# Expert weights of the second layer read by TensorE from the resident table, at a register's address

## The chip, the cores and the metric

One core of a Trainium2 chip. The metric is device time in microseconds of one execution, and the time quoted for a kernel is the median of its runs.

## What is computed

The reference takes x of 16 x 256 tokens with 128 features. Each token is normalised (xn). One branch is causal attention over xn with 16 heads of 8, low-rank terms on q, k and v and position slopes. The other is a mixture of experts over the same xn: a router picks one of 8 experts for each token, and the sum runs over all experts of a masked input.

```python
for i in range(num_experts):
    mask = (indices == i).astype(x.dtype)[..., None]
    xi = x * mask
    h = jax.nn.relu(xi @ W1[i] + b1[i])
    out = out + (h @ W2[i] + b2[i])
...
x = x + s * g        # s: attention of xn, g: silu of the experts' sum
```

W1[i] is 128 x 512, W2[i] is 512 x 128. All of it is float32.

## The kernel before, in words

Tokens are sorted by expert. Each of the 39 slot tiles holds 128 rows of one expert; a small table on the chip, `tile_expert`, gives the expert's number for each tile. GpSimd scatters the normalised rows into a DRAM buffer in sorted order, the expert stage runs over the 39 tiles, and GpSimd gathers the results back by token. The weights of all eight experts lie in SBUF in `w_all`, a row of 1036 float32 for each expert and partition: 512 of W1, 512 of W2 (four chunks of 128 hidden units), 4 of b1, and 8 that VectorE works out from b1.

Every engine has its own written order of instructions, and semaphores tie them together. The attention is 16 steps, one for each sequence; the expert stage stands between step 4 and step 5 in the order of TensorE, ScalarE, VectorE and SyncE (`attention_steps`, `EXPERTS_AFTER`). So the attention does not go on while the experts run, and TensorE leaves the stage only when all results are copied out of PSUM. Steps 5 to 15 also apply the gate to the gathered rows.

In the stage, for tile t (r = t % 3 is the slot):

- SyncE loads 128 sorted rows (`load_rows`, L379) and stores results (`store_y`, L383).
- TensorE turns the rows (`turn_rows`, L1143); ScalarE copies them out of PSUM (its own `turn_rows`, L610).
- ScalarE's `copy_weights` reads the expert's number into a register (`value_load`, L614) and copies that expert's 1036 columns from `w_all` into one of three slots (L616). It waits until output(t - 3), which read the same slot, is done.
- TensorE's `hidden(t)` (L1150) multiplies four chunks of W1 from the slot with the turned rows into one PSUM bank.
- VectorE's `relu(t)` (L850) makes `hT`, in four instructions, with the two bias columns from the slot.
- TensorE's `output(t)` (L1159) adds four matmuls of `hT` and W2 from the slot. VectorE's `keep_y` (L858) copies the result.

TensorE's order is hidden(t), turn_rows(t + 2), output(t - 1), then the same for t + 1. Tiles 3 to 35 run in a loop of three tiles, `pe.Fori(1, TURNS - 1)`; the first and the last three are written out. `output` begins with two waits, for the relu of its tile and for a free result bank. Each matmul of float32 shows as two records in the trace, so hidden and output are eight records each.

SyncE loads two experts in each of the steps 1 to 4 (`load_expert`, L350), between the stack loads of the attention (L309) and after the rows of maxima (L316). GpSimd's `sum_unselected` multiplies all of W2 with relu(b1), once.

Of the kernel before, what the change touches and what calls it, by code (L numbers as in the profile page):

```python
# [28 lines left out]
ALU = mybir.AluOpType  # L29
ACT = mybir.ActivationFunctionType  # L30
AX = mybir.AxisListType

P = 128
NB, T, D = 16, 256, 128
# [7 lines left out]
E, HID = 8, 512  # L42
VL = BLK + E
NC_H = HID // P
WE = HID + NC_H * D + NC_H
SUM_STEPS = (E * NC_H).bit_length() - 1
WB = WE + 2 * NC_H
SLOT_TILES = (NB * T + E * (P - 1)) // P
EPS = 1e-5
LN_GROUPS = (slice(0, NT // 4), slice(NT // 4, NT // 2), slice(NT // 2, NT))  # L50
# [42 lines left out]
def program(nc, x, w_dense, lora, br, w_experts, const_f32, const_bf16, q_const_rows, k_const_rows, out):  # L93
# [13 lines left out]
    with ctx:  # L107
# [106 lines left out]
        def wait(eng, name, value):  # L214

            if not isinstance(value, int) or value > 0:
                eng.wait_ge(S[name], value)
# [57 lines left out]
        def _(sp):  # L275
# [71 lines left out]
                sp.wait_ge(S[f"qk2_out{r}"], 32 * NB // 2)  # L347

            def load_expert(e):
                sp.dma_start(w_all[:, bass.ds(e, 1), 0:WE].rearrange("p o f -> p (o f)"),  # L350
                             w_experts[bass.ds(e, 1)].rearrange("o p f -> (o p) f")).then_inc(S["experts_in"], 16)

            def store_out(b0, b1):

# [47 lines left out]
        def _(pool):  # L402
# [66 lines left out]
            def sum_unselected():  # L469


                pool.wait_ge(S["crelu"], 1)
                pool.wait_ge(S["scattered"], 16 * NT)
                terms = xn_all[:, 0:E * NC_H, :]
                pool.tensor_tensor(terms.rearrange("p (e c) d -> p e c d", e=E),
                                   w_all[:, :, HID:HID + NC_H * D].rearrange("p e (c d) -> p e c d", c=NC_H),
                                   rb1[:, :, :].unsqueeze(3).to_broadcast([P, E, NC_H, D]), ALU.mult).then_inc(S["c_sum"], 1)
                for n in range(SUM_STEPS):
                    half = E * NC_H >> (n + 1)
                    pool.wait_ge(S["c_sum"], n + 1)  # L480
                    pool.tensor_tensor(terms[:, 0:half, :], terms[:, 0:half, :], terms[:, half:2 * half, :], ALU.add).then_inc(S["c_sum"], 1)
# [34 lines left out]
        def _(act):  # L516
# [88 lines left out]
            def experts():  # L605

                def turn_rows(t, r):
                    act.wait_ge(S["xsT_ps"], t + 1)
                    wait(act, "h_ps", t - 2)
                    act.activation(xsT_slot[:, r, :], bank[6][:, r * P:(r + 1) * P], ACT.Copy).then_inc(S["xsT_done"], 1)  # L610

                def copy_weights(t, r):

                    e = act.value_load(tile_expert[0:1, bass.ds(t, 1)], min_val=0, max_val=E - 1)  # L614
                    wait(act, "y_ps", t - 2)
                    act.activation(w_slot[r], w_all[:, bass.ds(e, 1), :].rearrange("p o f -> p (o f)"), ACT.Copy).then_inc(S["w_done"], 1)  # L616


                turn_rows(0, 0)
                act.wait_ge(S["tile_expert_done"], 1)  # L620
                act.wait_ge(S["bias_done"], 2)
                copy_weights(0, 0)
                turn_rows(1, 1)
                copy_weights(1, 1)

                act.activation(rb1[:, :, :], w_all[:, :, HID + NC_H * D:WE], ACT.Relu).then_inc(S["crelu"], 1)
                turn_rows(2, 2)
                copy_weights(2, 2)
                with act.Fori(1, TURNS) as k:
                    for r in range(3):  # L630
                        turn_rows(k * 3 + r, r)
                        copy_weights(k * 3 + r, r)
                act.wait_ge(S["c_bc_ps"], 1)
                act.activation(c_bc[:, :], bank[7][:, 0:D], ACT.Copy).then_inc(S["c_bc_done"], 1)
# [5 lines left out]
        def _(dve):  # L640
# [205 lines left out]
            def relu(t, r):  # L846
                dve.wait_ge(S["h_ps"], t + 1)
                wait(dve, "y_ps", t - 2)
                for c in range(NC_H):
                    last = dve.tensor_scalar(hT[:, r, c, :], bank[r][:, c * P:(c + 1) * P], w_slot[r][:, WE + c:WE + c + 1],  # L850
                                             w_slot[r][:, WE + NC_H + c:WE + NC_H + c + 1], ALU.max, ALU.add)
                last.then_inc(S["h_done"], 1)

            def keep_y(t, r, turn):
# [4 lines left out]

            def experts():  # L860

                dve.wait_ge(S["experts_in"], 16 * E)
                b1 = w_all[:, :, HID + NC_H * D:WE]
                dve.tensor_scalar(w_all[:, :, WE:WE + NC_H], b1, -1.0, None, ALU.mult).then_inc(S["bias_done"], 1)
                dve.tensor_scalar(w_all[:, :, WE + NC_H:WB], b1, 0.0, None, ALU.min).then_inc(S["bias_done"], 1)
                relu(0, 0)
                for t in (1, 2):
                    relu(t, t)
                    keep_y(t - 1, t - 1, None)
                relu(3, 0)  # L870
                keep_y(2, 2, None)
                for t in (4, 5):
                    relu(t, t - 3)
                    keep_y(t - 1, t - 4, 1)
                with dve.Fori(2, TURNS) as k:
                    relu(k * 3, 0)
                    keep_y(k * 3 - 1, 2, k - 1)
                    for r in (1, 2):
                        relu(k * 3 + r, r)
                        keep_y(k * 3 + r - 1, r - 1, k)  # L880
                keep_y(SLOT_TILES - 1, 2, TURNS - 1)
# [13 lines left out]
        def _(pe):  # L895
# [237 lines left out]
            def experts():  # L1133
                b = EXPERTS_AFTER

                pe.wait_ge(S["max_done"], (b + 3) * NU)
                pe.wait_ge(S["exp_done"], (b + 1) * NU)
                pe.wait_ge(S["s_done"], b)

                def turn_rows(t, r, turn):  # L1140
                    pe.wait_ge(S[f"xs_in{r}"], turn * 16 + 16)
                    wait(pe, "xsT_done", t)
                    pe.transpose(bank[6][:, r * P:(r + 1) * P], xs_slot[:, r, :], ident_f).then_inc(S["xsT_ps"], 1)  # L1143

                def hidden(t, r):
                    pe.wait_ge(S["xsT_done"], t + 1)
                    pe.wait_ge(S["w_done"], t + 1)
                    wait(pe, "h_done", t - 2)
                    for c in range(NC_H):
                        last = pe.matmul(bank[r][:, c * P:(c + 1) * P], w_slot[r][:, c * P:(c + 1) * P],  # L1150
                                         xsT_slot[:, r, :], start=(c == 0),
                                         stop=True, skip_group_check=True)
                    last.then_inc(S["h_ps"], 1)

                def output(t, r):
                    pe.wait_ge(S["h_done"], t + 1)
                    wait(pe, "y_done", t - 2)
                    for c in range(NC_H):
                        last = pe.matmul(bank[3 + r][:, 0:D], hT[:, r, c, :], w_slot[r][:, HID + c * D:HID + (c + 1) * D],  # L1159
                                         start=(c == 0), stop=(c == NC_H - 1))  # L1160
                    last.then_inc(S["y_ps"], 1)
                def add_row():

                    pe.wait_ge(S["c_sum"], 1 + SUM_STEPS)
                    pe.matmul(bank[7][:, 0:D], ones_f, xn_all[:, 0, :], start=True, stop=False)
                    pe.matmul(bank[7][:, 0:D], ones_f[0:E, :], b2_sb, start=False, stop=True).then_inc(S["c_bc_ps"], 1)


                turn_rows(0, 0, 0)
                turn_rows(1, 1, 0)  # L1170
                hidden(0, 0)
                turn_rows(2, 2, 0)

                pe.wait_ge(S["oT_done"], b + 1)
                pe.wait_ge(S["nmaxT_done"], b + 2)
                for t in (1, 2):
                    hidden(t, t)
                    turn_rows(t + 2, t - 1, 1)
                    output(t - 1, t - 1)
                with pe.Fori(1, TURNS - 1) as k:  # L1180
                    for r in range(3):
                        hidden(k * 3 + r, r)
                        turn_rows(k * 3 + r + 2, (r + 2) % 3, k + (r + 2) // 3)
                        output(k * 3 + r - 1, (r + 2) % 3)
                add_row()
                for t in range(SLOT_TILES - 3, SLOT_TILES):
                    hidden(t, t % 3)
                    if t + 2 < SLOT_TILES:
                        turn_rows(t + 2, (t + 2) % 3, (t + 2) // 3)
                    output(t - 1, (t - 1) % 3)  # L1190
                output(SLOT_TILES - 1, 2)
                pe.wait_ge(S["c_bc_done"], 1)
                pe.wait_ge(S["y_done"], SLOT_TILES)
# [81 lines left out]
```

## Time and profile before

| | us |
|---|---|
| median of 3 runs | 382.19 (381.31 to 382.46) |
| the profiled execution | 382.02 |
| its span, first to last instruction | 380.3 |

| engine | busy, us |
|---|---|
| TensorE matmuls (PE) | 324.3 (85% of the span) |
| TensorE weight loads (PEld, beside PE) | 221.5 |
| VectorE (DVE) | 264.7 |
| ScalarE (ACT) | 213.8 |
| GpSimd (POOL) | 169.8 |

How to read it: the span is what the trace covers; the execution's own time is 1.7 us longer. Busy shares are averages over stages with different limits, so each stage is read for itself. PEld is the loading of the operand that stays in the array; it overlaps the matmuls. Register, semaphore and branch instructions do not count as busy; where the trace has them, they carry the engine's name with a q (ACTq). A line number is the line of the kernel above. The ends of matmuls are modelled.

### The profile page before, as it was taken

To read this page: it belongs to the slowest core of one execution; us is meant where nothing else is said; L and a number is where in the kernel's file an instruction comes from. 1 tells how busy PE (TensorE), PEld (TensorE's weight loads), DVE (VectorE), ACT (ScalarE), POOL (GpSimd) and SP (SyncE) were. 2 spreads that over 40 slices of the span, in tenths; PEclk is the share of its full clock that TensorE was granted. 3 is DMA by queue.
4 is the path that set the end of the run, shared out by engine and by line. 5 is a ranking of instruction groups with operands and counts; after the bars stand their busy time and mean duration, and the time that the engine had idled before them with its cause. 6 is when DMAs were issued, how large, how long until landed. Compare 5 with 4: busy or idle time off the path is not lost.

```text
span 380.3 us, 13332 instructions
## 1 busy us (share of the span) xinstructions
PE 324.3 (85%) x5048; PEld 221.5 (58%) x5048; DVE 264.7 (70%) x654; ACT 213.8 (56%) x426; POOL 169.8 (45%) x177
## 2 busy tenths in 40 slices
PE   6873894986799898799999998678899999999993
PEld 2442452644355555599999998344555545555562
DVE  3646465576786686378888886648998888988431
ACT  1324472354466565666666662446677676676871
POOL 2133452545187784296000000368886887613341
PEclk9685798799899999999999999969999999999997
DMA  7999687556376555112222221313332233203210
GB/s 211 186 319 276 197 241 250 159 170 212 113 240 223 177 171 218 39 48 71 69 69 69 69 69 35 115 45 95 112 87 87 86 110 97 86 22 98 81 29 28
DMA packets 55346, 48.29 MB, mean 127 GB/s; under 512 B 4600, under 2 KB 49272, under 8 KB 55296
## 3 DMA queue, kind: packets, MB, share of 16 engines
q1 hardware_dynamic: 52480, 41.29, 36.5%
q0 software_dynamic: 2816, 6.30, 5.3%
q8 instruction: 36, 0.59, 0.6%
q14 instruction: 14, 0.11, 0.1%
HBM read 25.29 MB, written 21.89 MB: 124 GB/s over the span
## 4 chain that ended last, share of the span: by engine, by line
PE 50%; DVE 22%; DMA 10%; SPq 7%; ACT 5%; issue 4%; POOL 1%; ACTq 0%; DVEq 0%; POOLq 0%
DVE row_max L710 10%; PE bank L1150 10%; PE bank L1159 9%; PE bank L1007 8%; PE bank L1054 8%; DMA qk_parts<-w_slots 5%; DVE w_slots L827 5%; SPq L301 3%; PE bank L1015 3%; ACT probs L586 2%; SPq L309 2%; PE bank L1064 2%; DMA k_stack<-qk_parts 2%; PE bank L1086 2%; DMA xn_all<-expert_rows,slot_of 2%
## 5 line engine op out<-in xcount | busy, mean ns | idle before, releaser
L710 DVE TENSOR_REDUCE row_max<-bank 128x2 f32<-128x512 f32 (+3 forms) x176 | 107.4, 628 | 33.4 <-PE bank L984 32.9
L586 ACT ACTIVATE probs<-bank 128x512 f32<-128x512 f32 (+1 forms) x176 | 94.6, 557 | 62.2 <-PE bank L1015 61.4
L1007 PE MATMUL bank<-q_stack,k_stack 64*64 64x64 bf16 (+3 forms) x1024 | 76.3, 263 | 8.4 <-DVE row_max L710 5.8
L976 PE MATMUL bank<-k_stack,q_stack 54*64 54x64 bf16 (+3 forms) x1024 | 77.0, 265 | 7.4 <-DVE row_max L710 7.4
L1007 PEld LDWEIGHTS bank<-q_stack,k_stack 64*64 64x64 bf16 x1024 | 47.3, 144 | 37.5 <-issue 25.0
L1054 PE MATMUL bank<-probs,v_diag 128*32 128x64 f32 (+3 forms) x1024 | 59.0, 316 | 11.6 <-ACT probs L586 10.1
L850 DVE TENSOR_SCALAR hT<-bank,w_slots 128x128 f32<-128x128 f32 x156 | 53.3, 404 | 18.6 <-PE bank L1150 18.5
L446 POOL DMA_INDIRECT xn_all<-expert_rows,slot_of x32 | 30.6, 955 | 70.2 <-DMA expert_rows<-y_slot 62.1
L616 ACT ACTIVATE w_slots<-w_all 128x1036 f32 x39 | 41.6, 1067 | 24.2 <-PE bank L1159 23.2
L1015 PE MATMUL bank<-cb 64*64 64x128 bf16 (+2 forms) x352 | 54.9, 302 | 0.0
L984 PE MATMUL bank<-cb 64*64 64x128 bf16 (+2 forms) x352 | 54.6, 306 | 0.0
L976 PEld LDWEIGHTS bank<-k_stack,q_stack 54*64 54x64 bf16 x1024 | 46.5, 144 | 10.1 <-DVE row_max L710 9.1
L1150 PE MATMUL bank<-xnT_slot,w_slots 128*128 128x128 f32 x312 | 42.7, 281 | 1.4 <-ACT w_slots L616 1.4
L1159 PE MATMUL bank<-w_slots,hT 128*128 128x128 f32 x312 | 41.5, 276 | 0.5 <-DVE hT L850 0.5
L1054 PEld LDWEIGHTS bank<-probs,v_diag 128*32 128x32 f32 x1024 | 19.9, 110 | 37.7 <-ACT probs L586 24.0
L1150 PEld LDWEIGHTS bank<-xnT_slot,w_slots 128*128 128x128 f32 x312 | 39.2, 197 | 1.7 <-issue 1.6
L440 POOL DMA_INDIRECT sorted_rows<-xn_all,slot_of x32 | 30.9, 967 | 18.9 <-DVE slot_of L795 9.8
L1159 PEld LDWEIGHTS bank<-w_slots,hT 128*128 128x128 f32 x312 | 38.2, 193 | 0.7 <-DVE hT L850 0.7
L417 POOL TENSOR_TENSOR w_slots<-w_slots 128x512 bf16<-128x512 f32 x16 | 18.6, 1164 | 44.3 <-ACT w_slots L543 42.5
L827 DVE RECIPROCAL w_slots<-w_slots 128x192 f32<-128x192 f32 (+2 forms) x20 | 28.4, 1422 | 8.2 <-ACT w_slots L578 8.2
L925 PE MATMUL bank<-xnT_slot,w_eff 128*128 128x256 f32 x64 | 31.0, 618 | 0.0
L701 DVE TENSOR_TENSOR w_slots<-bank,w_slots 128x512 f32<-128x512 f32 x16 | 11.0, 688 | 26.9 <-ACT w_slots L536 26.9
(116 smaller groups left out, 457.1 us busy)
## 6 DMA issues: line engine op xcount, KB each, us to landing
qk_parts<-w_slots SPq DMA_DIRECT2D x32, 192.0 KB, 2.8
q_stack<-qk_parts SPq DMA_DIRECT2D x32, 192.0 KB
k_stack<-qk_parts SPq DMA_DIRECT2D x32, 192.0 KB
w_all<-w_experts SPq DMA_DIRECT2D x8, 514.0 KB
qk_parts<-w_slots SPq DMA_DIRECT2D x32, 128.0 KB, 2.6
sorted_rows<-zeros SPq DMA_DIRECT2D x1, 2496.0 KB, 18.9
xn_slot<-sorted_rows SPq DMA_DIRECT2D x39, 64.0 KB, 1.8
expert_rows<-y_slot SPq DMA_DIRECT2D x39, 64.0 KB, 1.5
```

Source lines behind the costliest of these rows:

```text
L586: act.activation(probs[:, u, 0:w], score_bank(i, r, u)[:, 0:w], ACT.Exp).then_inc(S["exp_done"], 1)
L616: act.activation(w_slot[r], w_all[:, bass.ds(e, 1), :].rearrange("p o f -> p (o f)"), ACT.Copy).then_inc(S["w_done"], 1)
L710: dve.tensor_reduce(row_max[r][:, n, pairs[0]:pairs[-1] + 1], bank[first_bank + (u + r) % 2][:, 0:ln_u * len(pairs)].rearrange("p (c k) -> ...
L827: dve.reciprocal(piece, piece).then_inc(S["gate_recip_done"], 1)
L850: last = dve.tensor_scalar(hT[:, r, c, :], bank[r][:, c * P:(c + 1) * P], w_slot[r][:, WE + c:WE + c + 1], w_slot[r][:, WE + NC_H + c:WE + ...
L976: pe.matmul(bank[first_bank + (u + r) % 2][to, c * ln_u:(c + 1) * ln_u], q[rows, p, n::NBLK], blocks(k[rows, p, :], 0, n + 1), start=(c == ...
L984: last = pe.matmul(bank[first_bank + (u + r) % 2][to, 0:ln_u * len(pairs)].rearrange("p (c k) -> p c k", k=ln_u)[:, :, n::n + 1], ident_b[ ...
L1007: pe.matmul(score_bank(b, r, u)[rows, c * ln_u:(c + 1) * ln_u], k[rows, p, kb::NBLK], blocks(q[rows, p, :], kb, NBLK), start=(c == 0), sto ...
L1015: last = pe.matmul(score_bank(b, r, u)[rows, 0:ln_u * len(pairs)].rearrange("p (c k) -> p c k", k=ln_u)[:, :, 0::n + 1], ident_b[rows, row ...
L1054: last = pe.matmul(by_block[:, :, kb:NBLK], v_diag[r][:, kb, p, :], probs[:, w, c * ln_u:(c + 1) * ln_u], start=(kb == 0 and g == 0), stop ...
L1150: last = pe.matmul(bank[r][:, c * P:(c + 1) * P], w_slot[r][:, c * P:(c + 1) * P], xsT_slot[:, r, :], start=(c == 0), stop=True, skip_grou ...
L1159: last = pe.matmul(bank[3 + r][:, 0:D], hT[:, r, c, :], w_slot[r][:, HID + c * D:HID + (c + 1) * D], start=(c == 0), stop=(c == NC_H - 1))
```

## The change

W2 is no longer copied. A row of `w_all` is ordered anew: W1, b1, the 8 worked-out bias columns, then W2 from column 524 (`W2`) on. ScalarE copies the first 524 columns only. TensorE's `output` reads the expert's number into a register of its own, behind its two waits, and its four matmuls take W2 straight from `w_all` at that register's address. TensorE waits once, at the start of the stage, for the table of experts. The loads of the experts become two DMAs for each expert (516 and 512 columns), since the worked-out columns lie between them, and the count that VectorE waits for doubles. The host concatenates the weights in the new order. `w_slots` keeps its size.

```diff
-WE = HID + NC_H * D + NC_H
+B1 = HID
-WB = WE + 2 * NC_H
+W2 = HID + 3 * NC_H
+WB = W2 + NC_H * D
...
             def load_expert(e):
-                sp.dma_start(w_all[:, bass.ds(e, 1), 0:WE].rearrange("p o f -> p (o f)"),
-                             w_experts[bass.ds(e, 1)].rearrange("o p f -> (o p) f")).then_inc(S["experts_in"], 16)
+                src = w_experts[bass.ds(e, 1)].rearrange("o p f -> (o p) f")
+                for c0, c1, at in ((0, B1 + NC_H, 0), (B1 + NC_H, B1 + NC_H + NC_H * D, W2)):
+                    sp.dma_start(w_all[:, bass.ds(e, 1), at:at + c1 - c0].rearrange("p o f -> p (o f)"), src[:, c0:c1]).then_inc(S["experts_in"], 16)
...
-                    act.activation(w_slot[r], w_all[:, bass.ds(e, 1), :].rearrange("p o f -> p (o f)"), ACT.Copy).then_inc(S["w_done"], 1)
+                    act.activation(w_slot[r][:, 0:W2], w_all[:, bass.ds(e, 1), 0:W2].rearrange("p o f -> p (o f)"), ACT.Copy).then_inc(S["w_done"], 1)
...
-                dve.wait_ge(S["experts_in"], 16 * E)
+                dve.wait_ge(S["experts_in"], 32 * E)
...
             def experts():
                 b = EXPERTS_AFTER

+                pe.wait_ge(S["tile_expert_done"], 1)
                 pe.wait_ge(S["max_done"], (b + 3) * NU)
...
                 def output(t, r):
                     pe.wait_ge(S["h_done"], t + 1)
                     wait(pe, "y_done", t - 2)
+                    e = pe.value_load(tile_expert[0:1, bass.ds(t, 1)], min_val=0, max_val=E - 1)
                     for c in range(NC_H):
-                        last = pe.matmul(bank[3 + r][:, 0:D], hT[:, r, c, :], w_slot[r][:, HID + c * D:HID + (c + 1) * D],
+                        last = pe.matmul(bank[3 + r][:, 0:D], hT[:, r, c, :], w_all[:, bass.ds(e, 1), W2 + c * D:W2 + (c + 1) * D].rearrange("p o d -> p (o d)"),
                                          start=(c == 0), stop=(c == NC_H - 1))
                     last.then_inc(S["y_ps"], 1)
```

The other lines of the diff put the new column numbers into VectorE's bias work and relu, ScalarE's `rb1`, GpSimd's sum and the host's concatenation.

## Rows read from the trace of the kernel before

**Rows 1.** The page: busy time of each engine, and the chain that ended last
```profile
PE 324.3 (85%) x5048; PEld 221.5 (58%) x5048; DVE 264.7 (70%) x654; ACT 213.8 (56%) x426; POOL 169.8 (45%) x177
...
PE 50%; DVE 22%; DMA 10%; SPq 7%; ACT 5%; issue 4%; POOL 1%; ACTq 0%; DVEq 0%; POOLq 0%
DVE row_max L710 10%; PE bank L1150 10%; PE bank L1159 9%; PE bank L1007 8%; PE bank L1054 8%; DMA qk_parts<-w_slots 5%; DVE w_slots L827 5%; SPq L301 3%; PE bank L1015 3%; ACT probs L586 2%; SPq L309 2%; PE bank L1064 2%; DMA k_stack<-qk_parts 2%; PE bank L1086 2%; DMA xn_all<-expert_rows,slot_of 2%
```

**Rows 2.** Stages: window, length, busy us (instructions) of PE, PEld, DVE, ACT, POOL; clock; DMA share, GB/s
```profile
98.00:158.00 60.00, 52.12 (x1198) 30.51 (x1198) 42.35 (x95) 35.26 (x71) 36.16 (x37) 1.00 0.52 179
...
163.00:230.00 67.00, 67.00 (x598) 66.76 (x598) 54.56 (x175) 44.05 (x70) 13.83 (x6) 1.00 0.23 66
```

**Rows 3.** The chain that ended last, 190 to 196 us: start, us, what
```profile
191.59 0.89 PE bank L1159 x8
192.48 0.89 PE bank L1150 x8
193.49 0.89 PE bank L1159 x8
```

**Rows 4.** ScalarE's groups, 165 to 230 us: busy us, mean ns, idle before and its end
```profile
L616 ACT ACTIVATE w_slots<-w_all 128x1036 f32 x35 | 37.4, 1067 | 22.5 <-PE bank L1159 22.5
...
L610 ACT ACTIVATE xnT_slot<-bank 128x128 f32<-128x128 f32 x34 | 9.2, 271 | 0.0
```

**Rows 5.** Timeline of two tiles, 190 to 196 us: start, us, engine, line
```profile
190.31 0.97 PEld L1150 LDWEIGHTS bank<-xnT_slot,w_slots 128*128 128x128 f32 x8
...
191.61 1.37 DVE L850 TENSOR_SCALAR hT<-bank,w_slots 128x128 f32<-128x128 f32 x4 [0.33 <-PE bank L1150]
...
193.22 0.97 PEld L1159 LDWEIGHTS bank<-w_slots,hT 128*128 128x128 f32 x8
...
194.11 0.97 PEld L1150 LDWEIGHTS bank<-xnT_slot,w_slots 128*128 128x128 f32 x8
```

**Rows 6.** Timeline of the stage's last tile
```profile
233.95 1.37 DVE L850 TENSOR_SCALAR hT<-bank,w_slots 128x128 f32<-128x128 f32 x4
...
235.37 0.97 PEld L1159 LDWEIGHTS bank<-w_slots,hT 128*128 128x128 f32 x8 [0.73 <-DVE hT L850]
```

**Rows 7.** Timeline of the stage's start
```profile
158.07 1.07 ACT L616 ACTIVATE w_slots<-w_all 128x1036 f32 x1 [0.64 <-issue]
159.04 0.26 ACT L610 ACTIVATE xnT_slot<-bank 128x128 f32<-128x128 f32 x1
...
159.25 1.32 PEld L1150 LDWEIGHTS bank<-xnT_slot,w_slots 128*128 128x128 f32 x8 [1.57 <-issue]
...
164.17 1.07 ACT L616 ACTIVATE w_slots<-w_all 128x1036 f32 x1 [0.79 <-PE bank L1159]
```

**Rows 8.** Line L614 on ScalarE's queue, whole run: ns min/median/max, first and last start
```profile
L614 ACTq FUSED_REGOPS  x75: 42/152/168, 157.7 to 230.8; - x75
L614 ACTq TENSOR_LOAD <-tile_expert x39: 273/278/487, 157.2 to 230.5; - x39
L614 ACTq SEQ_ASSERT  x39: 18/18/23, 157.9 to 230.9; - x39
```

**Rows 9.** Line L614, 193.5 to 194.5 us
```profile
L614 ACTq FUSED_REGOPS  x2: 43/98/152, 193.6 to 194.0; - x2
...
L614 ACTq SEQ_ASSERT  x1: 18/18/18, 194.2 to 194.2; - x1
```

**Rows 10.** Line L616, 163 to 164.5 us
```profile
L616 ACTq FUSED_REGOPS  x1: 46/46/46, 164.1 to 164.1; - x1
```

**Rows 11.** Line L614, 163 to 164.5 us
```profile
L614 ACTq SEQ_ASSERT  x1: 18/18/18, 163.7 to 163.7; - x1
```

**Rows 12.** SyncE's queue, 95 to 160 us: start, us, line, transfer
```profile
115.91 0.90 SPq L350 DMA_DIRECT2D w_all<-w_experts  x2
118.18 1.62 SPq L309 DMA_DIRECT2D q_stack<-qk_parts  x2
```

**Rows 13.** Line L614, 158 to 159.4 us
```profile
L614 ACTq TENSOR_LOAD <-tile_expert x1: 281/281/281, 158.1 to 158.1; - x1
```

More of the change, by code:

```diff
@@ L475, in sum_unselected @@
                 pool.tensor_tensor(terms.rearrange("p (e c) d -> p e c d", e=E),
-                                   w_all[:, :, HID:HID + NC_H * D].rearrange("p e (c d) -> p e c d", c=NC_H),
+                                   w_all[:, :, W2:WB].rearrange("p e (c d) -> p e c d", c=NC_H),
                                    rb1[:, :, :].unsqueeze(3).to_broadcast([P, E, NC_H, D]), ALU.mult).then_inc(S["c_sum"], 1)
@@ L624, in experts @@
                 copy_weights(1, 1)
-                act.activation(rb1[:, :, :], w_all[:, :, HID + NC_H * D:WE], ACT.Relu).then_inc(S["crelu"], 1)
+                act.activation(rb1[:, :, :], w_all[:, :, B1:B1 + NC_H], ACT.Relu).then_inc(S["crelu"], 1)
                 turn_rows(2, 2)
@@ L849, in relu @@
                 for c in range(NC_H):
-                    last = dve.tensor_scalar(hT[:, r, c, :], bank[r][:, c * P:(c + 1) * P], w_slot[r][:, WE + c:WE + c + 1],
-                                             w_slot[r][:, WE + NC_H + c:WE + NC_H + c + 1], ALU.max, ALU.add)
+                    last = dve.tensor_scalar(hT[:, r, c, :], bank[r][:, c * P:(c + 1) * P], w_slot[r][:, B1 + NC_H + c:B1 + NC_H + c + 1],
+                                             w_slot[r][:, B1 + 2 * NC_H + c:B1 + 2 * NC_H + c + 1], ALU.max, ALU.add)
                 last.then_inc(S["h_done"], 1)
@@ L860, in experts @@
             def experts():
-                dve.wait_ge(S["experts_in"], 16 * E)
-                b1 = w_all[:, :, HID + NC_H * D:WE]
-                dve.tensor_scalar(w_all[:, :, WE:WE + NC_H], b1, -1.0, None, ALU.mult).then_inc(S["bias_done"], 1)
-                dve.tensor_scalar(w_all[:, :, WE + NC_H:WB], b1, 0.0, None, ALU.min).then_inc(S["bias_done"], 1)
+                dve.wait_ge(S["experts_in"], 32 * E)
+                b1 = w_all[:, :, B1:B1 + NC_H]
+                dve.tensor_scalar(w_all[:, :, B1 + NC_H:B1 + 2 * NC_H], b1, -1.0, None, ALU.mult).then_inc(S["bias_done"], 1)
+                dve.tensor_scalar(w_all[:, :, B1 + 2 * NC_H:W2], b1, 0.0, None, ALU.min).then_inc(S["bias_done"], 1)
                 relu(0, 0)
@@ L1255 @@
     w1, w2, b1 = (np.asarray(a) for a in (L0_ffn_W1, L0_ffn_W2, L0_ffn_b1))
-    w_experts = np.concatenate([w1, w2.reshape(E, NC_H, P, D).transpose(0, 2, 1, 3).reshape(E, P, NC_H * D),
-                                b1.reshape(E, NC_H, P).transpose(0, 2, 1)], axis=2)
+    w_experts = np.concatenate([w1, b1.reshape(E, NC_H, P).transpose(0, 2, 1),
+                                w2.reshape(E, NC_H, P, D).transpose(0, 2, 1, 3).reshape(E, P, NC_H * D)], axis=2)
     const_f32, const_bf16, q_rows, k_rows = shape_constants()
```

## The prediction

> **What bounds the kernel now.** I read the page first: TensorE carries half of the chain that ended last, and the two expert matmul lines, L1150 (hidden layer) and L1159 (second layer), carry about a tenth each [rows 1]. The change touches only the expert stage, so the table by stages comes next: from 163 to 230 us TensorE is busy for the whole 67.00 us at granted clock 1.00, the full one of its two levels, 2.4 GHz [rows 2]. The chain inside that stage has TensorE alone: eight matmul records of L1159, eight of L1150, a short transpose between, with L1159 starting at 191.59 and again at 193.49, so 1.90 us for each of the 39 tiles [rows 3]. ScalarE, whose work the change cuts, waits: from 165 to 230 us its copies L616 were busy 37.4 us, and ahead of them stood 22.5 us of idle time that L1159 ended, by giving a slot back [rows 4]. Its copy is therefore off the path, and a shorter one there is worth nothing; the name that ends last is TensorE, and the question is what the change puts into TensorE's own queue.
>
> How much room TensorE's queue has is read from the timeline of one tile. The weight loads of hidden(t) begin at 190.31. VectorE's relu of that tile runs from 191.61 for 1.37 us, so to 192.98, which is 2.67 us after 190.31. The weight loads of output(t) begin at 193.22, only 0.24 us after the relu's end; hidden(t+2) follows 0.89 us later, at 194.11 [rows 5]. Where TensorE really does wait for a relu, at the last tile, it starts at 235.37, and the relu ended at 233.95 + 1.37 = 235.32 [rows 6]: a release costs 0.05 us. So the loop hidden, relu, output, hidden of two tiles later closes in 3.80 us now, with 0.24 - 0.05 = 0.19 us to spare.
>
> **Part 1, ScalarE's copy.** It shrinks from 1036 to 524 columns. By the two ScalarE sizes of the stage, 1067 ns for 1036 columns and 271 ns for 128 [rows 4], a column costs 0.88 ns and the new copy 0.62 us: 39 x 0.45 us of ScalarE time, all of it in place of the wait above. Only at the start is the copy on the path: the first copy begins at 158.07 and lasts 1.07 us, and the first hidden layer's weight load begins at 159.25 [rows 7]. There 0.45 us goes. The later copies of the start are covered by TensorE's own matmuls.
>
> **Part 2, the register load on TensorE.** Each of the 39 outputs gets a value_load after its two waits (relu done, y bank free). TensorE's queue shows no such load in this trace; the nearest rows are ScalarE's, which runs the same value_load for each tile: register arithmetic, a TENSOR_LOAD of 278 ns (273 to 487), more register arithmetic of 152 ns, an assertion of 18 ns [rows 8]. In a steady tile the first of these starts at 193.6 and the assertion at 194.2 [rows 9], 0.60 us. The address arithmetic of the instruction that uses the register comes behind it: 46 ns, from about 164.10 to an ACTIVATE at 164.17 [rows 7, 10], 0.07 us. I take V = 0.67 us from the end of the waits to the first matmul. The bounds: below, the plain sum of the five instructions, 43 + 278 + 152 + 18 + 46 ns = 0.54 us, and nothing at all if the load is hidden (a rival below); above, 0.88 us, with the slowest of the 39 loads. I take the measured stretch because it is the same instructions, unhindered.
>
> Is it hidden? The load stands behind the waits in TensorE's queue, and what is behind it are the four matmuls of this output, then hidden(t+2) and its transpose. The waits end at 192.98 + 0.05. The loop becomes 2.67 + 0.05 + 0.67 + 0.89 = 4.28 us for two tiles against 3.80: **0.24 us more for each tile**. It is half of the excess because a late output(t) delays hidden(t+2), not hidden(t+1). For 38 outputs 9.1 us; the last output, where TensorE already waits for the relu, pays all of V, 0.67 us. What is late next: ScalarE's and VectorE's waits for L1159 and L1150 grow by as much, the stores of y and the gathers that start the gate come later, and the attention steps behind the stage start later on TensorE; nothing after the stage is known to absorb it, since TensorE holds until all y are done.
>
> That a sequencer holds at such a wait is seen on ScalarE: its assertion of one tile is done at 163.7, the register arithmetic that carries the wait for the free slot runs only at 164.1 [rows 10, 11].
>
> A page bears on the load's price. The row shows 278 ns. The Trainium skill, "DMA: Bandwidth & Descriptors", section "Latency and other measured facts", gives a floor of about 600 ns for a tensor_load; the trace does not agree on ScalarE. By that figure V would be 0.99 us, the loop 4.60 us, and the sum an estimated 15.7 us instead of 9.3.
>
> **Part 3, the rest.** The four matmuls read w_all in place of a slot, the same 128 rows and columns, so 0.89 us as now. Their addresses need register arithmetic: even 152 ns before each of the four is 0.61 us, under the 0.89 us that they execute; cost 0 while matmuls before them cover it, and the first one's share is in V. SyncE issues two DMAs for each expert, four a step in place of two in steps 1 to 4. Two take 0.90 us; after them SyncE idles from 116.81 to 118.18, waiting for TensorE [rows 12]. Two more take 0.90 of these 1.37 us: cost 0; without that cover it would be 0.9 us in each of four steps, on the stack loads. The bytes stay the same. The bias reads, VectorE's relu and GpSimd's sum only change columns: 0. TensorE's new wait on the tile table at the stage's start was met long before (ScalarE reads that table from 157 on).
>
> **Sum.** +9.1 + 0.67 - 0.45 = +9.3 us. The profiled execution took 382.02 us (span 380.3), 0.17 below the median of the runs shown, so I predict 391.3 us. With V from 0.54 to 0.88 the same working gives +6.7 + 0.54 - 0.45 = +6.8 and +13.1 + 0.88 - 0.45 = +13.5: 388.8 to 395.6.
>
> **Rivals.**
>
> A dearer load or issue. If TensorE's sequencer loads as slowly as ScalarE did once (487 ns), 395.6 us; if register arithmetic of 152 ns stands before each of the eight matmul records of an output, 8 x 0.152 = 1.22 us against 0.89 adds 0.33 us to a round of two tiles, 0.165 us a tile, 6.4 us: 397.7 us. For: no row shows TensorE doing either. Against: the median of ScalarE's loads is 278 ns [rows 8]. The skill's floor named above points the same way.
>
> The load is hidden: **no change**. It decides at V = 0.19 us, the spare above. Below that, the stage runs at 1.90 us a tile as before, and only the start's gain is left: -0.45, 381.6 us. It could come so if the waits went along with the matmuls and did not hold the sequencer, so that the load ran under hidden(t+1). For it: on ScalarE the load of tile 1 runs at 158.1, though the turn_rows ahead of it begins only at 159.04 [rows 7, 13]; the sequencer passes an instruction that waits in a queue. Against: here the waits are written ahead of the load, and what the load begins with is sequencer work, which waits in [rows 10, 11]. The Trainium skill, "Perfetto Trace Analysis", section "Per-engine timelines", has the same picture for compute instructions: pushed into a wait queue, while the sequencer decodes the next; the load of [rows 13] agrees. By it the load would hide only if a compute instruction carried the waits.
>
> Half hidden: V between 0.2 and 0.5, if the first register arithmetic or one of the waits overlaps; at V = 0.35, 0.08 x 38 + 0.35 - 0.45 = +2.9, 385.0 us.
>
> **Chances.** The forecast 0.60, dearer 0.20, half hidden 0.08, hidden 0.12. About 0.3% (1.15 us) is what a measurement of this kernel tells from no change. The hidden case lies within it; I give 0.04 to faster, for a start that also wins back the full clock sooner, and 0.10 to no change. Slower: 0.86. The likeliest case's own range is 388.8 to 395.6; with most of dearer and the half-hidden case, 384.5 to 399.0.
>
> **What would show it.** Right: a TENSOR_LOAD on TensorE's queue 39 times; L1159's weight loads waiting for about 0.4 to 0.5 us on "issue" or the relu, in nearly every tile; L1159 starts about 2.14 us apart; TensorE busy under 0.92 of the stage with the clock still 1.00 (from 98 to 158 us it was busy 52.12 of 60 and held 1.00 [rows 2]); the copy L616 near 0.62 us with a longer wait. Wrong: starts 1.90 us apart (hidden), or over 2.25 (dearer), a clock below 1.00 in the stage, or a changed time outside it.

## The result and the profile after

| | before | after |
|---|---|---|
| median, 10 runs each, us | 382.36 (381.0 to 384.55) | 396.95 (394.47 to 400.0) |
| profiled execution, us | 382.02 | 395.98 |
| its span, us | 380.3 | 394.3 |

The ratio is 1.0379, 95% interval 1.0341 to 1.0416: the change costs 3.8%, 14.6 us by the medians and 14.0 us by the two spans. It was forecast slower by 9.3 us; the sign and the place were right, and one term was too small. Some executions of a kernel take about 1% longer than its others; the ratios leave them out, so a ratio can differ a little from the quotient of two medians.

The page of the changed kernel, busy time and the chain that ended last; against [rows 1] the second-layer line (now L1163) has gone from 9% to 11% of the chain:

```profile
PE 335.7 (85%) x5048; PEld 224.4 (57%) x5049; DVE 266.5 (68%) x654; ACT 200.2 (51%) x426; POOL 170.2 (43%) x177
...
PE bank L1163 11%; PE bank L1153 10%; DVE row_max L712 8%; PE bank L1009 8%; PE bank L1056 8%; DMA qk_parts<-w_slots 5%; DVE w_slots L829 4%; SPq L302 3%; PE bank L1017 3%; ACT probs L588 3%; SPq L310 2%; DMA k_stack<-qk_parts 2%; PE bank L1066 2%; PE bank L1088 2%; PE bank L1082 1%
```

The costliest groups of the same page (busy us, mean ns, then idle time ahead and what ended it):

```profile
L1163 PE MATMUL bank<-w_all,hT 128*128 x312 | 44.7, 286 | 4.4 <-issue 2.5
L1163 PEld LDWEIGHTS bank<-w_all,hT 128*128 128x128 f32 x312 | 37.8, 191 | 12.3 <-issue 12.3
...
L618 ACT ACTIVATE w_slots<-w_all 128x524 f32 x39 | 25.0, 640 | 35.6 <-PE bank L1163 34.6
```

ScalarE's copy did shrink, from 1067 to 640 ns, and what it gained it waits: 34.6 us for L1163, where the kernel before had 23.2 us for L1159 over the run (22.5 of them in [rows 4]). The loads of L1163's stationary operand now stand 12.3 us idle on "issue": TensorE waited for nothing that the profile shows but its own queue. The same line of the kernel before had 0.7 us:

```profile
L1159 PEld LDWEIGHTS bank<-w_slots,hT 128*128 128x128 f32 x312 | 38.2, 193 | 0.7 <-DVE hT L850 0.7
```

The stages (window, length, busy us of PE, PEld, DVE, ACT, POOL, clock, DMA share, GB/s):

```profile
98.00:158.00 60.00, 52.30 (x1202) 30.59 (x1198) 42.07 (x95) 35.34 (x71) 36.27 (x37) 1.00 0.54 179
163.00:230.00 67.00, 64.68 (x504) 57.70 (x505) 47.43 (x149) 26.87 (x60) 13.08 (x6) 1.00 0.20 57
```

The attention ahead of the stage is as in [rows 2] (52.30 busy us against 52.12). In the stage TensorE's matmuls are busy 64.68 of 67 us, not 67.00, its weight loads 57.70, not 66.76. The granted clock stays at 1.00, its 2.4 GHz level. At the stage's start, after a microsecond in which TensorE was all but idle, the clock is at its other level, 0.50, for a while in both kernels: its mean from 159 to 164 us is 0.66 in each. So no part of the loss is the clock's.

Two tiles in the timeline of the changed kernel, to be set beside [rows 5]:

```profile
201.57 1.37 DVE L852 TENSOR_SCALAR hT<-bank,w_slots 128x128 f32<-128x128 f32 x4 [0.88 <-PE bank L1153]
...
202.42 0.97 PEld L1153 LDWEIGHTS bank<-xnT_slot,w_slots 128*128 128x128 f32 x8
...
203.88 0.97 PEld L1163 LDWEIGHTS bank<-w_all,hT 128*128 128x128 f32 x8 [0.42 <-issue]
...
204.77 0.97 PEld L1153 LDWEIGHTS bank<-xnT_slot,w_slots 128*128 128x128 f32 x8
...
206.00 0.97 PEld L1163 LDWEIGHTS bank<-w_all,hT 128*128 128x128 f32 x8 [0.20 <-issue]
```

Here and below a start of an output is the start of its first weight load. The relu of this output ends at 201.57 + 1.37 = 202.94, and the output's weight loads begin at 203.88: 0.94 us, where [rows 5] had 0.24. The next output follows at 206.00, 2.12 us later. Over the stage the first output starts at 163.16 and the last at 249.37; before, it was 162.57 and 235.37 [rows 6]. That is 86.21 us for 38 intervals against 72.80, so 13.4 us more, 0.35 us for each tile. The rest of the 14.0, 0.6 us, lies ahead of the first output, and nothing was given back or lost behind the last one. The first output of the kernel before, then the first and the last of the changed one:

```profile
162.57 1.28 PEld L1159 LDWEIGHTS bank<-w_slots,hT 128*128 128x128 f32 x8
...
163.16 0.97 PEld L1163 LDWEIGHTS bank<-w_all,hT 128*128 128x128 f32 x8 [0.69 <-issue]
...
249.37 0.97 PEld L1163 LDWEIGHTS bank<-w_all,hT 128*128 128x128 f32 x8 [1.40 <-issue]
```

From the last line to the end of the span are 394.3 - 249.37 = 144.9 us; before, 380.3 - 235.37 = 144.9 [rows 6].

TensorE's queue now shows the load. Its line, whole run and one tile (the queue's rows stand under the name of the weight loads, PEldq):

```profile
L1161 PEldq FUSED_REGOPS  x72: 42/151/165, 162.7 to 249.0; - x72
L1161 PEldq TENSOR_LOAD <-tile_expert x39: 296/302/495, 162.2 to 248.6; - x39
L1161 PEldq SEQ_ASSERT  x39: 18/18/28, 163.0 to 249.2; - x39
```

```profile
L1161 PEldq FUSED_REGOPS  x2: 42/96/151, 203.0 to 203.5; - x2
L1161 PEldq TENSOR_LOAD <-tile_expert x1: 299/299/299, 203.1 to 203.1; - x1
L1161 PEldq SEQ_ASSERT  x1: 18/18/18, 203.7 to 203.7; - x1
```

```profile
L1163 PEldq FUSED_REGOPS  x2: 46/53/60, 203.8 to 203.9; - x2
```

In order: the relu ends at 202.94, the first register arithmetic starts at 203.0, the load at 203.1, arithmetic at 203.5, the assertion at 203.7, the address at 203.8, the weight loads at 203.88. Every matmul has one register instruction of its own ahead of it (156 of them in the run, 46 to 60 ns), but only the first of each four stands on the path.

### The profile page after: what moved, and what is told of

Read it like the earlier page. It is cut to its first block, busy times and chain, and to the rows that moved or that the text cites. A ratio compares the mean times of both kernels' runs of the same rounds, so it can differ in the third digit from the quotient of the medians.

```text
span 394.3 us, 13636 instructions
## 1 busy us (share of the span) xinstructions
PE 335.7 (85%) x5048; PEld 224.4 (57%) x5049; DVE 266.5 (68%) x654; ACT 200.2 (51%) x426; POOL 170.2 (43%) x177
## 4 chain that ended last, share of the span: by engine, by line
PE 51%; DVE 19%; DMA 10%; SPq 7%; issue 6%; ACT 5%; POOL 1%; ACTq 0%; DVEq 0%; POOLq 0%
PE bank L1163 11%; PE bank L1153 10%; DVE row_max L712 8%; PE bank L1009 8%; PE bank L1056 8%; DMA qk_parts<-w_slots 5%; DVE w_slots L829 4%; SPq L302 3%; PE bank L1017 3%; ACT probs L588 3%; SPq L310 2%; DMA k_stack<-qk_parts 2%; PE bank L1066 2%; PE bank L1088 2%; PE bank L1082 1%
## 5 line engine op out<-in xcount | busy, mean ns | idle before, releaser
L1163 PE MATMUL bank<-w_all,hT 128*128 x312 | 44.7, 286 | 4.4 <-issue 2.5
L1163 PEld LDWEIGHTS bank<-w_all,hT 128*128 128x128 f32 x312 | 37.8, 191 | 12.3 <-issue 12.3
L1153 PE MATMUL bank<-xnT_slot,w_slots 128*128 128x128 f32 x312 | 43.9, 285 | 1.0 <-ACT w_slots L618 1.0
L618 ACT ACTIVATE w_slots<-w_all 128x524 f32 x39 | 25.0, 640 | 35.6 <-PE bank L1163 34.6
```

Of the source, the lines that this page charges most:

```text
L1163: last = pe.matmul(bank[3 + r][:, 0:D], hT[:, r, c, :], w_all[:, bass.ds(e, 1), W2 + c * D:W2 + (c + 1) * D].rearrange("p o d -> p (o d)") ...
```

## The experiments

Seven kernels. The first four ran on one chip, beside 19 runs of the kernel before (median 384.53 us), the last three on another, beside 29 (383.10). So ratios are compared, not times.

**The load ahead of the waits.**

```diff
                 def output(t, r):
+                    e = pe.value_load(tile_expert[0:1, bass.ds(t, 1)], min_val=0, max_val=E - 1)
                     pe.wait_ge(S["h_done"], t + 1)
                     wait(pe, "y_done", t - 2)
-                    e = pe.value_load(tile_expert[0:1, bass.ds(t, 1)], min_val=0, max_val=E - 1)
```

> The change with TensorE's value_load moved ahead of the two waits of the output; the matmuls still take W2 from the table at the register's address. Theory (the price is what stands between the end of the waits and the first matmul): of the 0.91 us read in the changed kernel, from 202.97 to 203.88, only the address arithmetic and the issue stay behind the waits, about 0.2 us, which is the spare of the loop; so 1.90 us a tile and a time within 1 us of the kernel before, at best 0.4 us under it. Rival (matmuls at a register's address, or the arithmetic ahead of each, are what is slow): no less than 394 us. Second rival (layout, loads of the experts or clock): no less than 394 us.

Measured: 386.1 us, ratio 1.0054 (1.0012 to 1.0096). Nearly all of the loss is gone with the same 39 loads, the same register addresses, the same layout and the same short copy; both rivals fall. But the ratio's interval lies above 1, so a part was left. The weight loads of three outputs in this kernel's timeline, and the instructions of the loop's own line on TensorE's queue ahead of the third:

```profile
200.23 0.97 PEld L1163 LDWEIGHTS bank<-w_all,hT 128*128 128x128 f32 x8
...
202.13 0.97 PEld L1163 LDWEIGHTS bank<-w_all,hT 128*128 128x128 f32 x8
...
204.32 0.74 PEld L1163 LDWEIGHTS bank<-w_all,hT 128*128 128x128 f32 x6 [0.19 <-issue]
```

```profile
L1184 PEldq COMPARE_BRANCH  x1: 208/208/208, 202.5 to 202.5; - x1
L1184 PEldq FUSED_REGOPS  x1: 50/50/50, 202.8 to 202.8; - x1
```

```profile
L1159 PEldq TENSOR_LOAD <-tile_expert x1: 308/308/308, 203.5 to 203.5; - x1
L1159 PEldq SEQ_ASSERT  x1: 18/18/18, 204.0 to 204.0; - x1
```

From 200.23 to 202.13 are 1.90 us; to 204.32 another 2.19. Between the last two the queue turns back at the loop's end: a branch of 208 ns at 202.5, register work at 202.8, and the next load begins only at 203.5 and is done with its assertion at 204.0. The relu of that output had ended at 203.70. In the output before, at 202.13, the assertion stood at 201.6 and the relu ended at 201.89. So where the loop turns, every third tile and ten times in all (the eleventh branch leaves the loop), the output is late by 0.3 us. One more late start, 2.58 us, lies in the loop's first round of this profile; what held the queue there is not shown.

**The load alone, in the kernel before.**

```diff
                     pe.wait_ge(S["h_done"], t + 1)
                     wait(pe, "y_done", t - 2)
+                    e = pe.value_load(tile_expert[0:1, bass.ds(t, 1)], min_val=0, max_val=E - 1)
...
```

> The kernel before, W2 copied by ScalarE and read from the slot, with nothing but the value_load (and the one wait on the table) added to TensorE, behind the two waits; its register is not used by a matmul. Theory: behind the waits stand about 0.77 us (0.72 from the first register arithmetic to the assertion, and the issue), the loop of two tiles is 2.67 + 0.05 + 0.77 + 0.89 = 4.38 us, 0.29 us more a tile, about 11.8 us in all: 394 us. Rival (matmuls at a register's address): 382 us, no change. Second rival (layout, expert loads): 382 us.

Measured: 394.0 us, ratio 1.0287 (1.021 to 1.0365), so 11.0 us of 382.4. With W2 copied by ScalarE and not one matmul at a register's address, the loss is there. Its timeline:

```profile
199.18 0.97 PEld L1161 LDWEIGHTS bank<-w_slots,hT 128*128 128x128 f32 x8 [0.20 <-issue]
...
201.38 0.97 PEld L1161 LDWEIGHTS bank<-w_slots,hT 128*128 128x128 f32 x8 [0.28 <-issue]
...
203.54 0.97 PEld L1161 LDWEIGHTS bank<-w_slots,hT 128*128 128x128 f32 x8 [0.24 <-issue]
```

Starts 2.20 and 2.16 us apart. Over the stage, the first output starts at 162.46 and the last at 245.25, 82.79 us against 72.80 in the kernel before. The load without a matmul that uses its register costs 0.26 us a tile; the change as a whole costs 0.35.

**One load for all tiles.**

```diff
+                e = pe.value_load(tile_expert[0:1, 0:1], min_val=0, max_val=E - 1)
                 def turn_rows(t, r, turn):
...
                 def output(t, r):
-                    e = pe.value_load(tile_expert[0:1, bass.ds(t, 1)], min_val=0, max_val=E - 1)
```

> The change with one value_load at the start of the stage in place of 39; all outputs take W2 of the first tile's expert from the table, at that register's address (39 - 1 loads and the arithmetic of the addresses are left out, and the outputs of the other experts' tiles use the wrong W2). Theory: no load behind the waits, 1.90 us a tile, 381.5 to 382.5 us. Rival (a matmul at a register's address is itself slower): 394 us or more. If only the arithmetic ahead of each matmul were slow, this run is at 382 and the one with the load ahead of the waits is not.

Measured: 385.16 us, ratio 1.0043 (1.0006 to 1.0079). From the stage's fifth output to its 35th, every start is 1.90 us after the one before:

```profile
198.34 0.97 PEld L1164 LDWEIGHTS bank<-w_all,hT 128*128 128x128 f32 x8
...
200.23 0.97 PEld L1164 LDWEIGHTS bank<-w_all,hT 128*128 128x128 f32 x8
...
202.13 0.97 PEld L1164 LDWEIGHTS bank<-w_all,hT 128*128 128x128 f32 x8
```

A matmul at a register's address costs what one at a fixed address costs. The time is 0.4% above the kernel before, where a little less than before was forecast; with starts of 1.90 us the matmuls show no price that could be it. In this profile two starts at the stage's beginning are 2.78 and 2.77 us apart, where the kernel before had one of 2.21. The first falls into the stretch at the lower clock level, which came a microsecond later here: the clock is 0.50 from 161 to 164 us, where the kernel before has a mean of 0.63. The second is a wait for rows, at the transpose ahead of that output:

```profile
161.00:164.00 3.00, 3.00 (x16) 3.00 (x16) 2.57 (x8) 1.19 (x3) 3.00 (x1) 0.50 0.08 22
```

```profile
171.70 0.32 PE L1148 MATMUL bank<-cf,xn_slot 128*128 128x128 f32 x1 [0.61 <-DMA xn_slot<-sorted_rows]
```

The run with the loop of the kernel before written out, below, has such waits too, and no register load. Whether the other executions lose their 0.4% at the same two places is not shown.

**Two loads.**

```diff
+                    first = pe.value_load(tile_expert[0:1, bass.ds(t, 1)], min_val=0, max_val=E - 1)
                     e = pe.value_load(tile_expert[0:1, bass.ds(t, 1)], min_val=0, max_val=E - 1)
```

> The change with the value_load done twice in each output, behind the waits; the first register is not used by a matmul. Theory: a second load, its arithmetic and its assertion add about 0.65 us behind the waits, half of it to each tile: 0.33 x 38 + 0.65 = 13 us over the change, 410 us. Rival (matmuls at a register's address, the load being hidden): 397 us as the change. If the whole of a load, not half, were paid by each tile: 422 us.

Measured: 414.98 us, ratio 1.0826 (1.0746 to 1.0907): 31.6 us of 382.4 against the change's 14.5. The second load costs 17 us where half of it would be 13 and all of it 25. The timeline says why it is more than half (VectorE's relu, TensorE's weight loads), and the queue's line of the first load in the same tile:

```profile
200.46 1.37 DVE L852 TENSOR_SCALAR hT<-bank,w_slots 128x128 f32<-128x128 f32 x4 [0.51 <-PE bank L1153]
...
204.05 0.97 PEld L1164 LDWEIGHTS bank<-w_all,hT 128*128 128x128 f32 x8 [0.85 <-issue]
```

```profile
L1161 PEldq FUSED_REGOPS  x2: 46/98/151, 202.6 to 203.0; - x2
```

The relu ended at 200.46 + 1.37 = 201.83, yet the queue comes to the load only at 202.6. It is not the wait that releases it here: the queue's own instructions fill the tile. So it is in two tiles of three; in the third the queue still stands at the wait (one tile earlier the relu ended at 199.51, and the first register arithmetic starts at 199.6). With two loads TensorE's sequencer is the bound for most of the stage; with one, the queue stood at the wait when the relu ended (203.0 after 202.94, above), and only in the tile behind the loop's turn did it come about 0.1 us late.

**Layout and expert loads alone.** TensorE reads W2 from the slot, ScalarE copies all of the row:

```diff
-    act.activation(w_slot[r][:, 0:W2], w_all[:, bass.ds(e, 1), 0:W2].rearrange("p o f -> p (o f)"), ACT.Copy)
+    act.activation(w_slot[r], w_all[:, bass.ds(e, 1), :].rearrange("p o f -> p (o f)"), ACT.Copy)
...
-    w_all[:, bass.ds(e, 1), W2 + c * D:W2 + (c + 1) * D].rearrange("p o d -> p (o d)")
+    w_slot[r][:, W2 + c * D:W2 + (c + 1) * D]
```

> The new order of a weight row and the two loads for each expert alone; ScalarE copies all 1036 columns and TensorE reads W2 from the slot, with no register. Theory (the price is the load in TensorE's queue): no change, ratio 0.997 to 1.003. Rival (the half per cent that was left with the load ahead of the waits, and with one load, comes from the layout or the 16 loads): ratio 1.004 to 1.006, before the expert stage or in it.

Measured: 383.53 us, ratio 1.0026 (0.999 to 1.0063). No change that the runs can tell, inside what was forecast; but the interval holds the rival's 1.004 to 1.006 too, so the times alone do not exclude it. The trace leaves it little room: from the first output to the last are 236.53 - 163.69 = 72.84 us, before 72.80. Its stage begins 1.1 us later than in the kernel before, but that of the last run below, which changes nothing ahead of the stage, begins later still (164.13). SyncE's queue in this kernel, to be set beside [rows 12]:

```profile
117.12 1.85 SPq L353 DMA_DIRECT2D w_all<-w_experts  x4
119.39 0.82 SPq L310 DMA_DIRECT2D q_stack<-qk_parts  x1
```

Four DMAs take 1.85 us, and 0.42 us are left before the next stack load: they do lie in the gap.

**Load ahead of the waits, loop written out.**

```diff
-                with pe.Fori(1, TURNS - 1) as k:
+                for k in range(1, TURNS - 1):
```

on top of the first experiment.

> The change with the value_load ahead of the two waits and TensorE's loop of the stage written out, 33 tiles without a branch. In the run with the load ahead of the waits, every third output began 2.19 to 2.23 us after the one before, the others 1.90; between them TensorE's queue shows a branch of 0.2 us and its arithmetic. Theory: it is the loop's back edge, which the queue no longer runs ahead of; without it all starts are 1.90 us apart, 3.5 us less than in that run, and the time is that of the kernel before less the 0.45 us of the start: ratio 0.996 to 1.002. Rival (the load itself still shows in every third tile): 2.2 us every third tile again, ratio 1.005.

Measured: 385.57 us, ratio 1.0062 (1.0026 to 1.0099). The 2.2 us of every third tile are gone, so they were the back edge; the time did not follow. Other stalls came, at no fixed distance:

```profile
193.64 0.97 PEld L1163 LDWEIGHTS bank<-w_all,hT 128*128 128x128 f32 x8
...
196.11 0.97 PEld L1163 LDWEIGHTS bank<-w_all,hT 128*128 128x128 f32 x8 [0.55 <-issue]
```

**The kernel before, loop written out.** The same two lines, in the kernel before.

> The kernel before with TensorE's loop of the stage written out, and nothing else. Theory: the back edge is already covered there (all starts 1.90 us apart), so no change: ratio 0.997 to 1.003. Rival (the branch costs in the kernel before too, or the longer code costs in fetching): faster or slower by over 0.3%.

Measured: 384.9 us, ratio 1.0036 (1.0001 to 1.0071), a little outside what the theory allowed and on the rival's side. Here too some starts are late (2.64, 2.34, 2.17 and 2.51 us in this profile), with no load at all. The waits of TensorE from 164 to 240 us name the loads of the sorted rows (us in all, times, longest):

```profile
PE bank L1143 <- DMA xn_slot<-sorted_rows: 1.1, 3, 0.5
```

So writing the loop out takes the back edge away and puts about as much in its place. Why the row loads come late there was not tested, but the trace points at the fetching of the longer code, which the expectation named. From 165 to 232 us the DMA queue that the profile calls "instruction" carried five transfers, against one in the kernel before (transfers, MB, share):

```profile
q8 instruction: 5, 0.08, 0.5%
```

```profile
q8 instruction: 1, 0.02, 0.1%
```

Four of the five (between 170 and 172, 185 and 188, 201 and 204, 226 and 229 us) are each followed within 3 us by one of the four late starts, at 172.80, 188.40, 203.84 and 229.10. Beside the first, SyncE took 1.19 us to issue a row load that takes it 0.34 us as a rule:

```profile
170.77 1.19 SPq L379 DMA_DIRECT2D xn_slot<-sorted_rows  x1
```

None of the versions beats the kernel before.

## Why the prediction was right, and what it missed

**What bounds the stage.** Right. TensorE alone bounds it, ScalarE's shorter copy went into its wait for L1163, and only 0.3 us showed, at the start (the first hidden layer's weight loads at 158.93 instead of 159.25; 0.45 was forecast). Two of the prediction's own signs did not come, though. The starts are 2.27 us apart on average (86.21 / 38), beyond the 2.25 that it gave to the dearer load. And TensorE was to be busy under 0.92 of the stage, where its matmul records fill 0.97; these records overlap and their ends are modelled, and it is the weight loads, at 0.86, that show the gaps.

**Where the load lies.** Right, and shown: the load in the kernel before costs 2.9% without any other part of the change, and the change with the load ahead of its waits 0.5%. The rival "hidden" needed the waits to ride on the matmuls; in three tiles of the changed kernel from 201 to 208 us, the first register arithmetic starts 0.04 to 0.13 us after the relu's end, so they ride on the sequencer's instructions. That the sequencer runs ahead where no wait holds it, as the Trainium skill tells of a queue ("Perfetto Trace Analysis", section "Per-engine timelines"), is what the first experiment lives on, and its trace agrees: there the load runs under TensorE's matmuls.

**The size of V.** This is the step that failed, "I take V = 0.67 us from the end of the waits to the first matmul". It measured 0.94 - 0.05 = 0.89 us. With it the prediction's own working gives (0.89 - 0.19) / 2 = 0.35 us a tile, which is what the stage shows, and 0.35 x 38 + 0.89 - 0.45 = 13.7 us: 395.7 for the profiled execution, which took 395.98. So the loop over two tiles and the half stand; the term of the load was a quarter too small.

That the rest fits so closely is partly luck, for two smaller slips nearly cancel. The spare of 0.19 us was read from one tile. In every third tile of the kernel before it is 0.28: the relu ends at 194.78 and the output starts at 195.11, 0.33 us later.

```profile
193.41 1.37 DVE L850 TENSOR_SCALAR hT<-bank,w_slots 128x128 f32<-128x128 f32 x4 [0.24 <-PE bank L1150]
...
195.11 0.97 PEld L1159 LDWEIGHTS bank<-w_slots,hT 128*128 128x128 f32 x8
```

And the loop's turn, for which the sum has no term, is on the path in the changed kernel, where its branch now comes behind a wait. The hidden layer's weight loads follow the output's by 0.89 us elsewhere, and here by 1.07 (the output of 206.00 shown above):

```profile
207.07 0.97 PEld L1153 LDWEIGHTS bank<-xnT_slot,w_slots 128*128 128x128 f32 x8
```

Ten turns of some 0.18 us, shared between the two tiles in flight, are about 0.9 us of the 14.0 (an estimate from these starts).

V was too small because ScalarE's rows were taken for TensorE's. The load itself is hardly longer, 302 ns against 278, and the five instructions of the tile above last 42 + 299 + 151 + 18 + 60 = 570 ns against 0.54 us summed for ScalarE. What differs is the time between them: 0.89 - 0.57 = 0.32 us in five gaps on TensorE, 0.05 to 0.10 us each. On ScalarE the chain that ended last of the kernel before shows them as 0.03 to 0.05 us each (start, us, what):

```profile
157.70 0.03 issue
...
157.89 0.03 issue
157.92 0.02 ACTq L614
157.94 0.03 issue
...
158.02 0.05 issue
```

A small part is a slip in the working: its 0.60 us ends where the assertion starts, and its 0.07 us begins with the address arithmetic. The step between the two, 0.05 us in these rows and about 0.08 on TensorE, is in neither.

The bound "0.88 us, with the slowest of the 39 loads" came within 0.01 us of the measured 0.89 by luck, for another reason. The measured median, 396.95 us, and the profiled execution, 395.98, both lie above the likeliest case's own range, which ends at 395.6. The wide range holds them only because it took in most of the rival of a dearer load. That too is luck: the rival's time, 395.6 to 397.7, is the measured one, and its mechanism is not. TensorE's loads last 302 ns in the middle and 495 once, and the matmuls at a register's address cost nothing more than others. With the floor of about 600 ns in the Trainium skill ("DMA: Bandwidth & Descriptors", section "Latency and other measured facts") the trace agrees on neither engine.

TensorE's queue had rows in the trace of before, under PEldq, which the prediction did not look for: a branch of 215 ns at each turn of the loop (11 of them, the one that leaves the loop 83 ns) and register arithmetic. They would have shown the back edge that the changed kernel and the first experiment ran into.

```profile
L1180 PEldq FUSED_REGOPS  x11: 50/50/55, 164.3 to 221.9; - x11
...
L1180 PEldq COMPARE_BRANCH  x11: 83/215/231, 170.3 to 227.3; - x11
```

**The rest.** Right: the layout and the 16 loads, no measurable change; the four matmuls at a register's address, 1.90 us a tile in the run with one load; the clock, 1.00; the stages ahead and behind, as before.

## What to carry to other kernels

A register load on the engine that bounds a stage is priced by where it stands in that engine's queue: behind a wait it is paid from the wait's end, and ahead of it, it costs next to nothing as long as the queue runs ahead. Price it by the whole stretch from the first register instruction to the first matmul, with the gaps, not by the sum of its rows; and if, as here, the loop has two tiles in flight, each tile pays half of the delay. Count also what the queue does behind that wait, such as the loop's branch: it loses its cover. Taking work off an engine that only waits gains nothing, so look first at which name ends last in the stage.

## What was not expected of the hardware

Between sequencer instructions, TensorE left 0.05 to 0.10 us each (0.32 us in five gaps), ScalarE 0.03 to 0.05. A value_load on TensorE took 0.89 us from the end of its waits to the first weight load, of which the load is 0.30. A queue that ran far ahead hid a branch of 0.2 us at each turn of the loop (every start 1.90 us in the kernel before). With a load behind the waits the turn showed at 0.18 us, with the load ahead of them at 0.3 us, and with two loads the sequencer was the bound in two tiles of three. Written out, the loop lost the branch and gained transfers of instructions, five in the stage against one.
